# Two bias and remainder steps of VectorE placed one unit earlier, and the maxima's parts transposed from a 128-column tile

## The chip, the cores and the metric

One core of a Trainium2 chip runs the whole program. The metric is the device time of one execution in microseconds (us). Engines: PE is TensorE's matmul stream and PEld its weight loads, DVE is VectorE, ACT is ScalarE, POOL is GpSimd, SP is SyncE, whose queue issues every DMA of this kernel. A run is stated by its median; the trace comes from one profiled execution.

## The reference

x has shape 32 x 512 x 256 (batches, tokens, channels), float32. For each batch:

```python
xn  = layernorm(x)                               # no scale, no shift
c   = xn @ W_dkv.T                               # 64 latents
q   = (xn @ W_dq.T @ W_uq.T)  as 16 heads of 16
a_h = softmax(causal((q_h @ k_eff_h) @ c.T / 4)) # 16 heads, 512 x 512
y_h = a_h @ c @ v_eff_h
x1  = x + concat(y_h)
out = x1 + tanh(layernorm(x1) @ weight @ aux_weight1 @ aux_weight2 + bias)
```

## The kernel before

Weights are folded once: the three of the feed-forward part become `wf`, and keys and values come from the 128-row product `downT`. After that the work is a software pipeline written out by hand. The outer loop runs over the batches k = 0 to 31, the inner one over steps s = 0 to 3; a step takes a group of four heads. Each engine has its own function `step(k, s, par)`, and the order of its calls is the order of the engine's queue. Engines meet by semaphores alone. In step n = 4k+s the engines work on several groups at once:

- **Scores and maxima** of group n+2. TensorE writes the lower triangle of the score blocks in ten units (`scores`, line 800; 128 to 512 columns a matmul) into the two halves of `s_ps`. VectorE (`unit`, line 593) reads each unit, masks it and writes row maxima to `mx`. A unit on TensorE waits until the unit two before it has been read (`s_read`, line 797). Units 0, 2, 5 and 7 are one block of 512 columns, units 1, 3, 6 and 8 are 384 and 128 columns, units 4 and 9 are 256 and 256.
- **The maxima as rows** of group n+1. GpSimd (`negate`) splits each maximum into three bfloat16 parts in `nm`, 16 columns each, so 48 columns. TensorE transposes them (fill `M`, line 745) into the bank `sh_ps`, ScalarE copies rows 0 to 47 out (`nmT`), and a DMA puts them under the queries, so that the transposed scores come out with the maximum subtracted. `M` stands behind unit 4 of every step, ahead of unit 5 (`FILLS`, place (s, 2, 0)).
- **Transposed scores** of group n (lines 782 and 787), five pairs a step, and ScalarE's exponentials of them (line 498).
- **Outputs** of group n-1 (line 817, float32 matmuls whose weights have 32 columns), ScalarE's copy `yT`, the transpose back (fill `Y`, line 750) and VectorE's `normalise` behind its unit 6.

Fills share the bank `sh_ps`: TensorE starts one when the copy of the fill before has emptied it. Between them stands the rest, in the bank `pv_ps`:

- **Projections for the next batch** (`project`, line 719): queries p0 in step 0 and p2 in step 1, behind unit 5; keys p1 and p3 behind unit 8. ScalarE copies each to bfloat16 (`high`, line 470, semaphore `hi_ok`), VectorE takes the float32 remainder (`remainder`, line 580, semaphore `rest_ok`), ScalarE rounds it (`mid`), GpSimd takes what then remains (`low`). A projection waits on TensorE until the remainder of the one before is done. A queries' remainder stands behind VectorE's unit 6, ahead of `normalise`; a keys' remainder behind unit 0 of the next step.
- **The feed-forward product of the batch before** (`last_products`, line 767) in steps 2 and 3, half behind unit 5 and half behind unit 7. VectorE adds the bias (`add_bias`, line 616, tile `hb`) behind unit 8, then ScalarE takes the tanh and GpSimd adds the residual.

The moved calls issue no DMA. In the step of SP's queue stand the load of the residual, the DMA of the maxima, twelve DMAs of the parts in steps 0 and 2, the load of x in step 1 and the stores in step 3.

Of the kernel before, what the change touches and what calls it, by code (L numbers as in the profile page):

```python
# [6 lines left out]
BF16 = mybir.dt.bfloat16  # L7
# [3 lines left out]
P = 128  # L11
# [32 lines left out]
def block_kernel(nc, x, w_down, w_uq, w_uqT, w_uk, w_dq, w_uv, w_oT, w_1T, w_a1, w_a2, bias, out):  # L44
# [52 lines left out]
    with ExitStack() as ctx:  # L97
        def sb(name, shape, dt=F32):
            return ctx.enter_context(nc.sbuf_tensor(name, shape, dt))
# [47 lines left out]
        NM = HQ * NT  # L147
        mx = sb("mx", [P, NQ, NM])
        scrap = sb("scrap", [P, 2, T], BF16)
        nm = sb("nm", [P, 2, 3, NM], BF16)  # L150
        nr = sb("nr", [P, 2, 2, NM])
        nmT = sb("nmT", [3 * NM, 2, P], BF16)
        probs = [sb(f"probs{i}", [P, 2, T]) for i in range(RING)]
# [195 lines left out]
        @block.gpsimd  # L349
        def _(pool):  # L350
            passed = pool_passed

            def prelude():
                for t in (wk, wv, wq, ident, ident_b, causal, after):
                    nc.gpsimd.memset(t[:], 0.0)
                nc.gpsimd.memset(half[:], -0.5).then_inc(tri0, 1)
                pool.wait_ge(tri0, 1)
                for t in (ident, ident_b):
                    nc.gpsimd.affine_select(out=t[:], in_=t[:], compare_op=ALU.not_equal, fill=1.0, base=0,
                                            pattern=[[-1, P]], channel_multiplier=1)  # L360
                nc.gpsimd.affine_select(out=after[:], in_=after[:], compare_op=ALU.is_ge, fill=MASKED, base=0,
                                        pattern=[[0, 2], [1, P]], channel_multiplier=-1).then_inc(tri0, 1)
                tri = causal[:, T - P:T]
                pool.wait_ge(tri0, 2)
                nc.gpsimd.affine_select(out=tri, in_=tri, compare_op=ALU.is_ge, fill=MASKED, base=0,
                                        pattern=[[-1, P]], channel_multiplier=1).then_inc(consts, 1)
                pool.wait_ge(consts, 1)
                norm1(0)
                for f in range(2):
                    pool.sem_inc(xo_out[f], 16)  # L370
                pool.wait_ge(filled, fill_no(-2, 0, "A xT1") + 1)
                norm1(1)

            def norm(b, src, into, mean_var, done, chain, ok, tmp):
                ve_, rstd_, shift_, nshift_ = tmp
                wait_apart(pool, done, b + 1, passed)
                nc.gpsimd.tensor_scalar(ve_[:], mean_var[:, :, 1], 1.0, EPS, ALU.mult, ALU.add)\
                    .then_inc(chain, 1)
                pool.wait_ge(chain, b * 4 + 1)
                nc.gpsimd.tensor_tensor(rstd_[:], ve_[:], half[:], ALU.pow).then_inc(chain, 1)  # L380
                pool.wait_ge(chain, b * 4 + 2)
                nc.gpsimd.tensor_tensor(shift_[:], mean_var[:, :, 0], rstd_[:], ALU.mult).then_inc(chain, 1)
                wait_apart(pool, chain, b * 4 + 3, passed)
                nc.gpsimd.tensor_scalar(nshift_[:], shift_[:], -1.0, 1.0, ALU.mult, ALU.mult)\
                    .then_inc(chain, 1)
                wait_apart(pool, chain, b * 4 + 4, passed)
                for t in range(NT):
                    last = nc.gpsimd.tensor_scalar(into[:, t, :], src[:, t, :], rstd_[:, t:t + 1],  # L388
                                                   nshift_[:, t:t + 1], ALU.mult, ALU.add)
                last.then_inc(ok, 1)  # L390

            def norm1(b):
                norm(b, xin, xn, mv, mv1, pool1, xn_ok, (ve, rstd, shift, nshift))

            def norm2(b, par):
                norm(b, x1[par], xn2, mv2, mv2_ok, pool2, xn2_ok, (ve2, rstd2, shift2, nshift2))

            def low(b, p):
                which, g = p % 2, p // 2
                pool.wait_ge(mid_ok, b * 4 + (p + 1))  # L400
                nc.gpsimd.tensor_tensor(part[which][2][:, g, :], rest[which][:], part[which][1][:, g, :],  # L401
                                        ALU.subtract).then_inc(low_ok, 1)

            def negate(n, s):
                i = s % 2
                m = mx[:, s, :]
                wait_apart(pool, s_read, n * UNITS + UNITS, passed)
                nc.gpsimd.tensor_scalar(nm[:, i, 0], m, -1.0, 1.0, ALU.mult, ALU.mult).then_inc(neg, 1)  # L408
                pool.wait_ge(neg, n * 5 + 1)
                nc.gpsimd.tensor_tensor(nr[:, i, 0], m, nm[:, i, 0], ALU.add).then_inc(neg, 1)  # L410
                wait_apart(pool, neg, n * 5 + 2, passed)
                nc.gpsimd.tensor_scalar(nm[:, i, 1], nr[:, i, 0], -1.0, 1.0, ALU.mult, ALU.mult)\
                    .then_inc(neg, 1)
                pool.wait_ge(neg, n * 5 + 3)
                nc.gpsimd.tensor_tensor(nr[:, i, 1], nr[:, i, 0], nm[:, i, 1], ALU.add).then_inc(neg, 1)
                wait_apart(pool, neg, n * 5 + 4, passed)
                nc.gpsimd.tensor_scalar(nm[:, i, 2], nr[:, i, 1], -1.0, 1.0, ALU.mult, ALU.mult)\
                    .then_inc(neg, 1)

            def add_residual(k, s, par):  # L420
                to, q = slot(par, s, -1)
                at = x1[to][:, :, HQ * HS * q:HQ * HS * (q + 1)]
                if q == 0:
                    pool.wait_ge(r_in, k * 16 + 16)
                pool.wait_ge(emptied, fill_no(k, s, f"Y {s}") + 1)
                nc.gpsimd.tensor_tensor(at, at, yb[:, (s + 1) % 2], ALU.add).then_inc(x1_ok, 1)  # L426

            def add_ffn(b, f, par):
                pool.wait_ge(th_ok, b * 2 + (f + 1))
                pool.wait_ge(xo_out[f], b * 16 + 16)  # L430
                nc.gpsimd.tensor_tensor(xo[:, f], x1[par][:, 2 * f:2 * f + 2, :], hb[:, f], ALU.add)\  # L431
                    .then_inc(xo_ok, 1)

            def step(k, s, par):
                a, d = jobs(k)
                n = k * 4 + s
                if runs(k, s, 1):
                    negate(n + 1, (s + 1) % NQ)
                if s == 0 and has_batch(k + 2):
                    norm1(k + 2)  # L440
                if a and s in (1, 2):
                    low(k + 1, 2 * s - 2)
                    low(k + 1, 2 * s - 1)
                if d and s == 1:
                    norm2(k - 1, 1 - par)
                if d and s == 3:
                    add_ffn(k - 1, 0, 1 - par)
                if runs(k, s, -1):
                    add_residual(k, s, par)
                if d and s == 3:  # L450
                    add_ffn(k - 1, 1, 1 - par)

            def tail():
                norm2(NB - 1, (NB - 1) % 2)
                add_ffn(NB - 1, 0, (NB - 1) % 2)
                add_ffn(NB - 1, 1, (NB - 1) % 2)

            programme(pool, prelude, step, tail)
# [92 lines left out]
        def _(dve):  # L551
# [88 lines left out]
            def step(k, s, par):  # L640
                a, d = jobs(k)
                ahead = has_batch(k + 2) and not (known(k) and k < 0)
                for i in range(UNITS):
                    if runs(k, s, 2):
                        unit(k * 4 + (s + 2), (s + 2) % NQ, i)
                    if a and s in (1, 2) and i == 0:
                        remainder(k + 1, 2 * s - 1)
                    if a and s < 2 and i == 6:
                        remainder(k + 1, 2 * s)
                    if i == 6 and runs(k, s, -1):  # L650
                        normalise(k, s)
# [9 lines left out]
                        stats1(k + 2, [2, 3])  # L661
                    if ahead and (s, i) == (0, 2):
                        aggregate(k + 2, stats, stat1, mv, mv1)
                    if d and s > 1 and i == 8:
                        add_bias(k - 1, s - 2)

            def tail():
# [9 lines left out]
        def _(pe):  # L677
# [44 lines left out]
            def fill(k, s, name, halves):  # L722
# [19 lines left out]
                        last = mm(to[:, C * t:C * (t + 1)], downT[:, at:at + P], wv[:], start=True, stop=True)  # L742
                elif name[:1] == "M":
                    wait_apart(pe, neg, (k * 4 + (s + 1)) * 5 + 5, pe_passed)
                    last = nc.tensor.transpose(sh_bf[0:3 * NM, 0:P],  # L745
                                               nm[:, (s + 1) % 2].rearrange("p i m -> p (i m)"), ident_b[:])
                elif name[:1] == "Y":
                    pe.wait_ge(yT_ok, k * 4 + s)
                    for t in range(NT):
                        last = nc.tensor.transpose(to[:, P * t:P * (t + 1)], yT[:, (s + 1) % 2, P * t:P * (t + 1)],  # L750
                                                   ident[:])
                else:
                    if i == 0:
                        pe.wait_ge(xn2_ok, NB if known(k) and k == NB + 1 else k)
                    for t in range(NT):
                        last = nc.tensor.transpose(to[:, P * t:P * (t + 1)], xn2[:, t, P * i:P * (i + 1)],
                                                   ident[:])
# [151 lines left out]
```

## Time and profile before

| | |
|---|---|
| median of 3 runs | 1617.5 us (1616.1 to 1617.6) |
| profiled execution | 1616.15 us |
| its span | 1614.3 us |
| mean granted clock of TensorE | 0.991 |
| PE / DVE / ACT / POOL busy | 95% / 73% / 64% / 43% of the span |
| scores units and transposes of `nm` | 1280 and 128 |

The span is what the instructions cover; the execution's time holds 1.85 us more. Starts are in us from the span's start. TensorE pipelines: a matmul of bfloat16 that starts at one time lets the next start long before its own modelled end, so on PE the distance between two starts is the cost, not the length of a row. On the timeline, rows with x2 or x4 merge neighbours of one line.

### The profile page before, as it was taken

How to read it: one execution, taken by the hardware profiler on the slowest of the kernel's cores; microseconds unless marked ns; L12 is line 12 of the kernel's file. 1: busy time of each engine (PE TensorE's matmuls, PEld its weight loads, DVE VectorE, ACT ScalarE, POOL GpSimd, SP SyncE). 2: the span in 40 equal slices, each digit the busy share in tenths (PEclk: the TensorE clock that was granted, in tenths of full speed). 3: DMA queues.
4: the chain of work that ended last, by engine and by line, in shares of the span. 5: the costliest groups of instructions: out<-in, count | busy, mean ns of one | idle time of the engine just before them, and what ended most of it. 6: DMA issues, size and time to landing. Idle time of an engine off the chain costs nothing.

```text
span 1614.3 us, 34758 instructions
## 1 busy us (share of the span) xinstructions
PE 1533.7 (95%) x11802; PEld 902.6 (56%) x11802; DVE 1185.1 (73%) x5070; ACT 1034.2 (64%) x1441; POOL 691.5 (43%) x1484
## 2 busy tenths in 40 slices
PE   6999999999999999999999999999999999999995
PEld 3455555555555555555555555555555555565553
DVE  5777777777777777777777777777777777777771
ACT  2666666666666666666666666666666666666653
POOL 2344444444444444444443444443435443445332
PEclk8999999999999999999999999999999999999997
DMA  6234333333333333333333333243334243333220
GB/s 163 83 91 112 92 101 101 99 94 106 92 103 99 98 101 100 97 95 108 91 109 93 97 97 113 84 116 93 93 100 111 81 119 91 96 101 92 75 68 27
DMA packets 171316, 156.70 MB, mean 97 GB/s; under 512 B 21830, under 2 KB 171142, under 8 KB 171142
## 3 DMA queue, kind: packets, MB, share of 16 engines
q1 hardware_dynamic: 171142, 154.50, 33.9%
q8 instruction: 95, 1.56, 0.4%
q14 instruction: 79, 0.65, 0.1%
HBM read 35.32 MB, written 16.78 MB: 32 GB/s over the span
## 4 chain that ended last, share of the span: by engine, by line
PE 76%; DVE 16%; issue 4%; ACT 3%; POOL 1%; DMA 0%; SPq 0%; POOLq 0%; DVEq 0%
PE pv_ps L817 18%; PE s_ps L800 16%; PE st_ps L787 13%; DVE scrap L593 9%; PE pv_ps L767 7%; PE st_ps L782 5%; PE sh_ps L738 4%; PE pv_ps L719 3%; PE sh_ps L742 3%; DVE qrest L580 2%; PE sh_ps L734 2%; PE sh_ps L750 2%; DVE yb L606 2%; PE sh_ps L745 1%; DVE hb L616 1%
## 5 line engine op out<-in xcount | busy, mean ns | idle before, releaser
L593 DVE CUSTOM_DVE_ANT_0 scrap<-s_ps,causal 128x512 bf16<-128x512 f32 (+3 forms) x2048 | 905.0, 485 | 370.2 <-PE s_ps L800 366.2
L498 ACT ACTIVATE probs<-st_ps 128x1024 f32<-128x1024 f32 x640 | 653.6, 1021 | 222.3 <-PE st_ps L787 219.4
L800 PE MATMUL s_ps<-ks,qs 96*128 96x512 bf16 (+3 forms) x2048 | 479.9, 303 | 49.5 <-DVE mx L593 39.1
L787 PE MATMUL st_ps<-qs,ks 99*128 99x512 bf16 (+3 forms) x2048 | 442.7, 299 | 0.0
L782 PE MATMUL st_ps<-after,ident_b 128*128 128x256 bf16 (+1 forms) x1280 | 322.0, 252 | 0.6 <-ACT probs L498 0.6
L800 PEld LDWEIGHTS s_ps<-ks,qs 96*128 96x128 bf16 x2048 | 175.0, 97 | 235.0 <-DVE mx L593 144.2
L817 PE MATMUL pv_ps<-probs,vv 128*32 128x512 f32 (+3 forms) x4096 | 302.2, 435 | 1.7 <-ACT probs L498 1.1
L787 PEld LDWEIGHTS st_ps<-qs,ks 99*128 99x128 bf16 x2048 | 200.9, 98 | 119.6 <-issue 31.1
L426 POOL TENSOR_TENSOR x<-x,yb 128x256 f32<-128x256 f32 x128 | 92.8, 725 | 396.2 <-DVE yb L606 396.2
L817 PEld LDWEIGHTS pv_ps<-probs,vv 128*32 128x32 f32 x4096 | 125.8, 109 | 199.7 <-issue 176.5
L503 ACT ACTIVATE yT<-pv_ps 128x512 f32<-128x512 f32 x128 | 76.4, 597 | 196.1 <-PE pv_ps L817 196.1
L593 DVE DVE_READ_ACCUMULATOR2_ANT mx<- 128x1 f32 x2048 | 169.7, 83 | 0.0
L401 POOL TENSOR_TENSOR kpart<-krest,kpart 128x512 bf16<-128x512 f32 x62 | 71.8, 1158 | 179.9 <-ACT kpart L475 179.9
L782 PEld LDWEIGHTS st_ps<-after,ident_b 128*128 128x128 bf16 x1280 | 124.4, 97 | 38.1 <-issue 22.6
L767 PE MATMUL pv_ps<-wf,xn2T 128*128 128x256 f32 x504 | 131.4, 383 | 0.7 <-ACT xn2T L464 0.7
L431 POOL TENSOR_TENSOR xo<-x,hb 128x512 f32<-128x512 f32 x64 | 81.6, 1275 | 82.2 <-ACT hb L507 82.2
L767 PEld LDWEIGHTS pv_ps<-wf,xn2T 128*128 128x128 f32 x504 | 96.8, 193 | 12.7 <-ACT xn2T L464 1.1
L408 POOL TENSOR_SCALAR nm<-mx 128x16 bf16<-128x16 f32 x128 | 26.0, 203 | 132.2 <-DVE mx L593 132.2
L750 PE MATMUL sh_ps<-ident,yT 128*128 128x128 f32 x512 | 77.5, 274 | 0.8 <-ACT yT L503 0.8
L401 POOL TENSOR_TENSOR qpart<-qrest,qpart 128x512 bf16<-128x512 f32 x62 | 72.1, 1163 | 0.0
L388 POOL TENSOR_SCALAR xn<-xin,rstd,nshift 128x256 f32<-128x256 f32 x128 | 69.4, 555 | 3.3
L388 POOL TENSOR_SCALAR xn<-x,rstd,nshift 128x256 f32<-128x256 f32 x128 | 69.3, 555 | 3.3
(102 smaller groups left out, 1555.2 us busy)
## 6 DMA issues: line engine op xcount, KB each, us to landing
qs<-qpart SPq DMA_DIRECT2D x384, 128.0 KB, 2.4
ks<-kpart SPq DMA_DIRECT2D x384, 128.0 KB, 2.4
xin<-x SPq DMA_DIRECT2D x32, 512.0 KB, 3.6
x<-x SPq DMA_DIRECT2D x32, 512.0 KB, 4.1
out<-xo SPq DMA_DIRECT2D x64, 256.0 KB, 2.3
qs<-nmT SPq DMA_DIRECT2D x128, 12.0 KB
wa<-w_a SPq DMA_DIRECT2D x2, 256.0 KB, 3.5
woT<-w_oT SPq DMA_DIRECT2D x1, 256.0 KB, 3.3
```

The costliest lines, as they stand in the source:

```text
L388: last = nc.gpsimd.tensor_scalar(into[:, t, :], src[:, t, :], rstd_[:, t:t + 1], nshift_[:, t:t + 1], ALU.mult, ALU.add)
L401: nc.gpsimd.tensor_tensor(part[which][2][:, g, :], rest[which][:], part[which][1][:, g, :], ALU.subtract).then_inc(low_ok, 1)
L426: nc.gpsimd.tensor_tensor(at, at, yb[:, (s + 1) % 2], ALU.add).then_inc(x1_ok, 1)
L431: nc.gpsimd.tensor_tensor(xo[:, f], x1[par][:, 2 * f:2 * f + 2, :], hb[:, f], ALU.add)\
L498: nc.scalar.activation(probs[p_slot(par, s, 0, u)][:], st_ps[:, (s + u) % 2, :, :], ACT.Exp, scale=SCALE).then_inc(exp_ok, 1)
L593: last = nc.vector.tensor_tensor_reduce(scrap[:, i % 2, at:at + w], s_ps[:, i % 2, at:at + w], causal[:, T - w:T], 1.0, MASKED, ALU.add, A ...
L750: last = nc.tensor.transpose(to[:, P * t:P * (t + 1)], yT[:, (s + 1) % 2, P * t:P * (t + 1)], ident[:])
L767: last = mm(to[:, C * t:C * (t + 1)], xn2T[:, c, at:at + P], wf[:, c, :], start=c == 0, stop=c == CT - 1)
L782: mm(at_diagonal, ident_b[:], after[:, 0:masks, :], start=True, stop=False, skip_group_check=True)
L787: last = mm(to[:, at:at + T - P * j], ks[par][0:K_ST, h, P * j:P * (j + 1)], qs[par][0:K_ST, h, P * j:], start=False, stop=True, skip_grou ...
L800: last = mm(s_ps[:, i % 2, at:at + P * (j + 1)], qs[to][0:ROWS, h, P * j:P * (j + 1)], ks[to][0:ROWS, h, 0:P * (j + 1)], start=True, stop= ...
L817: last = mm(pv_ps[32 * hh:32 * (hh + 1), P * j:T], vv[vp][:, j, HQ * q + hh, :], probs[p_slot(par, s, -1, u)][:, b, at:at + T - P * j], st ...
```

## The change

There are three edits. VectorE's `add_bias` is called behind unit 7 instead of unit 8. The queries' `remainder` is called behind unit 5 instead of unit 6. The tile `nm` has 128 columns for each of its two halves instead of 48; GpSimd zeroes it in its prelude and still writes the first 48, and the transpose takes all 128.

```diff
-        nm = sb("nm", [P, 2, 3, NM], BF16)
+        nm = sb("nm", [P, 2, P], BF16)
...
-                for t in (wk, wv, wq, ident, ident_b, causal, after):
+                for t in (wk, wv, wq, ident, ident_b, causal, after, nm):
...
-                nc.gpsimd.tensor_scalar(nm[:, i, 0], m, -1.0, 1.0, ALU.mult, ALU.mult).then_inc(neg, 1)
+                nc.gpsimd.tensor_scalar(nm[:, i, 0:NM], m, -1.0, 1.0, ALU.mult, ALU.mult).then_inc(neg, 1)
...
-                    if a and s < 2 and i == 6:
+                    if a and s < 2 and i == 5:
                         remainder(k + 1, 2 * s)
...
-                    if d and s > 1 and i == 8:
+                    if d and s > 1 and i == 7:
                         add_bias(k - 1, s - 2)
...
-                    last = nc.tensor.transpose(sh_bf[0:3 * NM, 0:P],
-                                               nm[:, (s + 1) % 2].rearrange("p i m -> p (i m)"), ident_b[:])
+                    last = nc.tensor.transpose(sh_bf[:, 0:P], nm[:, (s + 1) % 2], ident_b[:])
```

## Rows read from the trace of the kernel before

**Rows 1.** Windows view, one batch: busy PE, PEld, DVE, ACT, POOL; clock; DMA; GB/s.
```profile
814.20:862.90 48.70, 47.26 (x369) 27.93 (x368) 36.76 (x158) 32.22 (x46) 21.65 (x46) 1.00 0.35 100
```

**Rows 2.** The page's chain of work that ended last, by engine.
```profile
PE 76%; DVE 16%; issue 4%; ACT 3%; POOL 1%; DMA 0%; SPq 0%; POOLq 0%; DVEq 0%
```

**Rows 3.** Timeline of TensorE around M, steps 2 and 3: start, us, instruction, [idle].
```profile
801.86 0.24 PE L745 MATMUL sh_ps<-ident_b,nm 128*48 128x128 bf16 x1
...
813.89 0.38 PE L800 MATMUL s_ps<-ks,qs 96*128 96x256 bf16 x2
814.20 0.24 PE L745 MATMUL sh_ps<-ident_b,nm 128*48 128x128 bf16 x1
814.37 0.39 PE L800 MATMUL s_ps<-ks,qs 96*128 96x512 bf16 x1
```

**Rows 4.** Timeline of TensorE around the outputs, step 3.
```profile
809.95 0.38 PE L800 MATMUL s_ps<-ks,qs 96*128 96x512 bf16 x1
810.26 2.36 PE L817 MATMUL pv_ps<-probs,vv 128*32 128x512 f32 x32
812.56 0.39 PE L800 MATMUL s_ps<-ks,qs 96*128 96x384 bf16 x2
812.79 0.61 PE L734 MATMUL sh_ps<-ident,xn 128*128 128x128 f32 x4
```

**Rows 5.** Timeline of ScalarE: copies in steps 2, 3 and 0.
```profile
801.21 0.59 ACT L464 ACTIVATE xn2T<-sh_ps 128x512 f32<-128x512 f32 x1
...
813.43 0.60 ACT L464 ACTIVATE xnT<-sh_ps 128x512 f32<-128x512 f32 x1
...
828.09 0.60 ACT L470 ACTIVATE qpart<-pv_ps 128x512 bf16<-128x512 f32 x1 [0.45 <-PE pv_ps L719]
```

**Rows 6.** The groups view: weight loads of M and of the feed-forward product.
```profile
L767 PEld LDWEIGHTS pv_ps<-wf,xn2T 128*128 128x128 f32 x504 | 96.8, 193 | 12.7 <-ACT xn2T L464 1.1 <-ACT yT L503 0.2
L745 PEld LDWEIGHTS sh_ps<-ident_b,nm 128*48 128x48 bf16 x128 | 12.6, 99 | 31.6 <-issue 13.9 <-ACT xn2T L464 10.6 <-ACT xnT L464 7.0
```

**Rows 7.** Timeline of VectorE, end of step 2: unit 7's end, unit 8, bias sum, unit 9's end.
```profile
806.12 0.08 DVE L593 DVE_READ_ACCUMULATOR2_ANT mx<- 128x1 f32 x1
806.61 0.56 DVE L593 CUSTOM_DVE_ANT_0 scrap<-s_ps,causal 128x384 bf16<-128x384 f32 x1 [0.40 <-PE s_ps L800]
...
807.30 0.69 DVE L616 TENSOR_TENSOR hb<-pv_ps,bias_b 128x512 f32<-128x512 f32 x1
...
808.59 0.08 DVE L593 DVE_READ_ACCUMULATOR2_ANT mx<- 128x1 f32 x1
```

**Rows 8.** Timeline of TensorE: units 0 and 1 of step 3, then of step 0.
```profile
807.44 0.39 PE L800 MATMUL s_ps<-ks,qs 96*128 96x512 bf16 x1
808.73 0.39 PE L800 MATMUL s_ps<-ks,qs 96*128 96x384 bf16 x2 [0.90 <-DVE mx L593]
...
819.88 0.38 PE L800 MATMUL s_ps<-ks,qs 96*128 96x512 bf16 x1 [0.19 <-DVE mx L593]
...
821.08 0.39 PE L800 MATMUL s_ps<-ks,qs 96*128 96x384 bf16 x2
```

**Rows 9.** Timeline of VectorE, unit 8 of step 3.
```profile
818.95 0.56 DVE L593 CUSTOM_DVE_ANT_0 scrap<-s_ps,causal 128x384 bf16<-128x384 f32 x1 [0.39 <-PE s_ps L800]
```

**Rows 10.** Timeline of VectorE, step 0: units 6 and 7.
```profile
828.92 0.56 DVE L593 CUSTOM_DVE_ANT_0 scrap<-s_ps,causal 128x384 bf16<-128x384 f32 x1 [0.84 <-PE s_ps L800]
...
830.84 0.68 DVE L593 CUSTOM_DVE_ANT_0 scrap<-s_ps,causal 128x512 bf16<-128x512 f32 x1
```

**Rows 11.** Timeline of TensorE, step 0: queries' projection and what follows, unit 8, unit 9.
```profile
826.97 1.02 PE L719 MATMUL pv_ps<-downT,wq 128*128 128x512 f32 x2
827.84 0.27 PE L782 MATMUL st_ps<-after,ident_b 128*128 128x256 bf16 x1
...
830.05 0.38 PE L800 MATMUL s_ps<-ks,qs 96*128 96x384 bf16 x2
...
831.59 0.39 PE L800 MATMUL s_ps<-ks,qs 96*128 96x256 bf16 x2
```

More of the change, by code:

```diff
@@ L407, in negate @@
                 wait_apart(pool, s_read, n * UNITS + UNITS, passed)
-                nc.gpsimd.tensor_scalar(nm[:, i, 0], m, -1.0, 1.0, ALU.mult, ALU.mult).then_inc(neg, 1)
+                nc.gpsimd.tensor_scalar(nm[:, i, 0:NM], m, -1.0, 1.0, ALU.mult, ALU.mult).then_inc(neg, 1)
                 pool.wait_ge(neg, n * 5 + 1)
-                nc.gpsimd.tensor_tensor(nr[:, i, 0], m, nm[:, i, 0], ALU.add).then_inc(neg, 1)
+                nc.gpsimd.tensor_tensor(nr[:, i, 0], m, nm[:, i, 0:NM], ALU.add).then_inc(neg, 1)
                 wait_apart(pool, neg, n * 5 + 2, passed)
-                nc.gpsimd.tensor_scalar(nm[:, i, 1], nr[:, i, 0], -1.0, 1.0, ALU.mult, ALU.mult)\
+                nc.gpsimd.tensor_scalar(nm[:, i, NM * 1:NM * 2], nr[:, i, 0], -1.0, 1.0, ALU.mult, ALU.mult)\
                     .then_inc(neg, 1)
                 pool.wait_ge(neg, n * 5 + 3)
-                nc.gpsimd.tensor_tensor(nr[:, i, 1], nr[:, i, 0], nm[:, i, 1], ALU.add).then_inc(neg, 1)
+                nc.gpsimd.tensor_tensor(nr[:, i, 1], nr[:, i, 0], nm[:, i, NM * 1:NM * 2], ALU.add).then_inc(neg, 1)
                 wait_apart(pool, neg, n * 5 + 4, passed)
-                nc.gpsimd.tensor_scalar(nm[:, i, 2], nr[:, i, 1], -1.0, 1.0, ALU.mult, ALU.mult)\
+                nc.gpsimd.tensor_scalar(nm[:, i, NM * 2:NM * 3], nr[:, i, 1], -1.0, 1.0, ALU.mult, ALU.mult)\
                     .then_inc(neg, 1)
```

## The prediction

> **What bounds the kernel now.** I read the granted clock first, then the chain of waits, then one batch on the timelines of TensorE and VectorE side by side, because the kernel repeats itself: the transposes of `nm` of one step lie 48.7 us apart from batch to batch. In such a batch TensorE is busy 47.26 of 48.70 us at a granted clock of 1.00 (2.4 GHz), VectorE 36.76, ScalarE 32.22, GpSimd 21.65, and the DMA engines are used to 0.35 [rows 1]. The chain has 76% on TensorE and 16% on VectorE [rows 2]. So TensorE sets the pace, VectorE takes over for short stretches, and an edit is worth what it takes from the distances between the starts of TensorE's matmuls. The reader is to look for two things: places where TensorE waits for VectorE to read a unit (ends of steps 2 and 3, and unit 9 of steps 0 and 1), and places where a matmul starts later than the columns of the one before explain.
>
> **The transpose of 128 columns (M).** First what a column costs. Unit 3 of step 3 has 384 and 128 columns in two matmuls and the next thing starts 0.23 us later, 812.56 to 812.79, though that next thing is a fill with waits of its own [rows 4]. So 512 columns cost 0.23, and 128 cost 0.06. Around M in step 3, unit 4 (also 512 columns) starts at 813.89, M at 814.20, unit 5 at 814.37 [rows 3]: 0.48 us for what by columns is 0.23 + 0.06 = 0.29. There is 0.08 too much in front of M and 0.11 too much behind it. What distinguishes M? It waits on semaphores, but so does the fill at 812.79, at no price. It is the one matmul here besides the outputs whose weights have fewer than 128 columns, 48 against 32. And the outputs pay the same in front: the unit ahead of them starts at 809.95, has 512 columns, and they start at 810.26, 0.08 late [rows 4]. I take it that going from weights of 128 columns to fewer and back costs 0.08 + 0.11 = 0.19, and that both go when M has 128.
>
> The Trainium skill, "TensorEngine Tiling (Array Packing)", section Key Properties, says that changing the tiling mode drains the engine; both rows agree with it. Against the change speaks "TensorE: Matmul & The Clock Gate", section LDWEIGHTS: a weight load takes time by its columns, P / 1.2 ns, so M's load would grow by an estimated 67 ns. By the same page's Fast Weight Load, 128 columns of a type other than float32 load about twice as fast, which would take that back. The load rule alone would turn M's part into a loss; it is a rival below.
>
> Where the 0.19 is on the path: in steps 0, 1 and 3 all of it. In step 2 M waits for ScalarE's copy of the fill before, which ends at 801.21 + 0.59 = 801.80, and M starts at 801.86 [rows 3, 5]; the 0.08 in front is hidden there and 0.11 remains. Step 3 is close to the same: its copy ends at 814.03 [rows 5] and lets M go at 814.09, while the columns let it go at 814.12, so the 0.08 is had in full but no more. Sum: 96 x 0.19 + 32 x 0.11 = 21.8 us. Bounds: +0 if the cause is another; lengthening is the rival's price. Behind M VectorE sits idle before unit 6 (0.84 us in step 0 [rows 10]), so an earlier unit 5 or 6 is taken up at once, and all that follows in the step is ordered by TensorE; the saving is not given back. ScalarE's copy of M still moves 48 rows, and GpSimd's three writes have the same 16 columns. The zeroing of `nm` stands once in GpSimd's prelude, ahead of `consts`; it happens once, I count it at 0, and a few tenths of a us would be the most.
>
> **The bias sum behind unit 7.** End of step 2: VectorE ends unit 7 so that it could go on at 806.12, but unit 8 arrives only at 806.61 (0.49 idle). Then unit 8 to 807.30, the bias sum 0.60, unit 9 until 808.59 + 0.08 [rows 7]. TensorE's unit 1 of step 3 needs unit 9 read: it starts at 808.73, 0.06 behind that, having idled 0.90 [rows 8]. With the bias sum at 806.12 it lies in the idle time: it ends for the queue at 806.72, unit 8 starts 0.11 later than now, unit 9 ends 0.49 earlier, and unit 1 starts at 808.24. TensorE's unit 0, which needs unit 8 read, moves from 807.44 to 807.55, and with its 0.23 is done by 807.78, well before 808.24. The bias sum's input is there: between the product's second half and the end of unit 8 TensorE still runs pair 4 of the transposed scores (1536 columns, 0.66 us at the rate above) and unit 8 (0.23), and unit 8 is at hand at 806.61, so the product was by 805.72, 0.40 before the new slot. Gain 0.49, in the 30 batches in which step 2 has both a bias sum and units: 14.7 us.
>
> Step 3 has the same shape and another end. Unit 8 starts at 818.95 after 0.39 idle [rows 9]; with the sum ahead of it it starts about 0.12 later. TensorE's unit 0 of step 0 waits for exactly this unit and moves from 819.88 to 820.00; behind it stands half of the fill `A down`, and unit 1 at 821.08 [rows 8]. That fill needs nearly all of the 1.20 us between, so unit 9's earlier reading gains nothing and up to 0.12 is lost. The 1.20 holds about 0.1 of waiting for unit 9 that now goes; I take a loss of 0.05, 30 x 0.05 = 1.5 us, bounds 0 and 3.6. Downstream, ScalarE's tanh, GpSimd's residual and SP's store come earlier; none of them holds TensorE. Part: 13.2 us, bounds 10 and 16.
>
> **The queries' remainder behind unit 5.** In step 0 its input is ScalarE's copy, 828.09 to 828.69 [rows 5]. With the 0.06 that a semaphore took above, VectorE can start at 828.75. Unit 6 cannot start before 828.92 and VectorE idles 0.84 until then [rows 10]. So the remainder begins 0.17 before unit 6 could, and pushes unit 6 to 829.35. What is queued behind the new wait is unit 6, `normalise` and unit 7; the three and the remainder take the same time in either order, so unit 7 starts at 830.68 instead of 830.84, and TensorE's unit 9, which waits for unit 7 read, at 831.43 instead of 831.59 [rows 11]. The price is on unit 8: it waits for unit 6 read, now at 829.35 + 0.69 + 0.08 = 830.12, so it starts at 830.19 instead of 830.05 [rows 11]. Behind it the keys' projection starts at 830.42; it needed the queries' remainder and stood at 830.40 before. A projection costs 0.87 (826.97 to 827.84 [rows 11]), which leaves unit 9 free at 831.29 to 831.35: VectorE's 831.43 is still what is late, so 0.16 is gained. Step 1 repeats this with the same distances. 62 places x 0.16 = 9.9 us. Bounds: if the projection's 1.19 behind unit 8's columns were all its own work, unit 9 would come 0.02 later than now, -1.2 us; if VectorE were no limit at all, 0.25 x 62 = 15.
>
> **Sum.** 21.8 + 13.2 + 9.9 = 44.9 us, 1.4 us a batch. From the profiled execution's 1616.15 that is 1571.3; the median lies 1.35 higher, so 1572.6; I say 1572.
>
> **Rivals.**
> 1. *The narrow weights are not what M pays for.* Its output is bfloat16 in PSUM, which the outputs' is not, and no row separates the two behind M; the outputs confirm only the part in front. If nothing goes, 1617.5 - 23.1 = 1594.4; if only one side goes, 96 x 0.08 = 7.7 or 128 x 0.11 = 14.1, so 1580 to 1587.
> 2. *M's weight load grows and shows.* Nothing in front hides it when M waits last. The nearest rows are loads of 99 ns for 48 bfloat16 columns and 193 ns for 128 float32 columns [rows 6]: at most 0.094 x 128 = 12 us on top of no gain, 1606. The skill's LDWEIGHTS rule would, as an estimate, make it 9. Against it: the second matmul of unit 3 has a bfloat16 load of 128 columns as well and the two matmuls cost no more than 0.23 [rows 4].
> 3. *The moved calls bring nothing.* TensorE finds another last wait at unit 1 and unit 9: then only M's part, 1617.5 - 21.8 = 1595.7.
> 4. *The remainder plugs VectorE.* Place: the new wait for ScalarE's copy ahead of unit 6, in 62 places. It decides from 0.17 us: if the copy ends later than 828.86 in step 0, unit 6 and behind it TensorE's unit 8 are held, 6.2 us for each 0.1. If one exponential (about 1.02 us) stood between, 62 x 0.86 = 53 us lost against 35 gained elsewhere: 1636, slower. Against it: ScalarE idled 0.45 for the projection before this copy [rows 5], so TensorE and not ScalarE times it, and the order of ScalarE's queue stays.
>
> **How the numbers follow.** Forecast 0.69; rival 1 0.16 (half of it partial); rival 2 0.03; rival 3 0.07; rival 4 0.03, and 0.02 for anything else that ends without a gain. The forecast's own bounds are 1564 to 1580 (remainder 15 instead of 10 and bias 16; or remainder at -1). The range 1565 to 1595 takes in the forecast and rivals 1 and 3 up to their edges. What a measurement of this kernel tells from no change is about 0.2%, 3 us: faster 0.94 (everything but rival 4 and the rest), within it 0.02, slower 0.04.
>
> **What would show it.** A batch of about 47.3 us instead of 48.7. Unit 4 to M 0.23 in step 3 and M to the next start 0.06 in all steps; if still 0.17, the width was not the cause. The bias sum directly behind unit 7 with no idle time ahead of unit 8 in step 2, unit 1 of step 3 some 0.5 sooner after unit 0; in step 3 unit 0 a little later. The queries' remainder ahead of unit 6, starting 0.06 after the copy's end, and TensorE's unit 8 to unit 9 1.24 instead of 1.54. Wrong it would be if TensorE had a wait that these rows do not show and that the shorter batch uncovers, above all on ScalarE's copies between steps, or if M's distances stay.

## The result

| | before | after |
|---|---|---|
| median of the runs | 1617.55 us (1616.1 to 1617.61) | 1571.63 us (1569.59 to 1573.25) |
| profiled execution's span | 1614.3 us | 1568.0 us |
| a batch, from M of step 0 to the next | 48.72 us | 47.29 us |

The ratio is 0.9718, with an interval of 0.9701 to 0.9734. 1572 had been forecast. A batch became 1.43 us shorter, forecast 1.4; about 31 such batches make 44 of the 46 us.

The windows view of one batch of the changed kernel, in the columns of [rows 1], and the page's chain by engine, which answers to [rows 2]:

```profile
791.13:838.42 47.29, 46.40 (x370) 27.82 (x369) 36.68 (x158) 32.05 (x46) 21.70 (x46) 1.00 0.36 103
...
PE 77%; DVE 16%; ACT 3%; issue 2%; POOL 1%; DMA 0%; POOLq 0%; DVEq 0%; ACTq 0%
```

The work of each engine in a batch is the same to within 0.2 us but for PE, whose modelled rows overlap; what shrank is the empty time between. The clock is 1.00 in both. VectorE's share of the chain did not move: it is 16% before and after, and the timelines below show where VectorE still holds TensorE.

M in step 3 and in step 0 of the changed kernel, TensorE's timeline, against [rows 3]. L799 here is line 800 of before:

```profile
790.91 0.38 PE L799 MATMUL s_ps<-ks,qs 96*128 96x256 bf16 x2
791.13 0.22 PE L745 MATMUL sh_ps<-ident_b,nm 128*128 128x128 bf16 x1
791.19 0.38 PE L799 MATMUL s_ps<-ks,qs 96*128 96x512 bf16 x1
...
803.05 0.38 PE L799 MATMUL s_ps<-ks,qs 96*128 96x256 bf16 x2
803.27 0.22 PE L745 MATMUL sh_ps<-ident_b,nm 128*128 128x128 bf16 x1
803.42 0.39 PE L799 MATMUL s_ps<-ks,qs 96*128 96x512 bf16 x1
```

In step 3 unit 4 to M is 0.22 where it was 0.31, and M to unit 5 is 0.06 where it was 0.17. In step 0 the part in front is gone as well, but 0.15 stays behind M. What that is, VectorE's timeline shows in the same place (reading of unit 3, then the queries' remainder, unit 6 and unit 7; against [rows 10]):

```profile
803.28 0.08 DVE L593 DVE_READ_ACCUMULATOR2_ANT mx<- 128x1 f32 x1
...
805.40 0.69 DVE L580 TENSOR_TENSOR qrest<-pv_ps,qpart 128x512 f32<-128x512 f32 x1 [0.54 <-ACT qpart L470]
806.01 0.55 DVE L593 CUSTOM_DVE_ANT_0 scrap<-s_ps,causal 128x384 bf16<-128x384 f32 x1
...
807.32 0.68 DVE L593 CUSTOM_DVE_ANT_0 scrap<-s_ps,causal 128x512 bf16<-128x512 f32 x1
```

Unit 3 is read at 803.36 and unit 5 starts on TensorE at 803.42: a wait of unit 5 on the unit two before it. In the kernel before it was covered by what M cost. There VectorE's last row of unit 3 in step 0 ends at 826.58, 0.17 ahead of unit 5 at 826.75, where 0.06 would have done:

```profile
826.50 0.08 DVE L593 DVE_READ_ACCUMULATOR2_ANT mx<- 128x1 f32 x1
```

So only 0.11 could be had there in front of M and behind it together, and the kernel before already showed it. The remainder starts 0.03 behind ScalarE's copy, which runs from 804.77 to 805.37. TensorE's units 8 and 9 of step 0, against [rows 11]:

```profile
806.83 0.39 PE L799 MATMUL s_ps<-ks,qs 96*128 96x384 bf16 x2
807.06 1.08 PE L719 MATMUL pv_ps<-downT,wk 128*128 128x512 f32 x2
808.07 0.39 PE L799 MATMUL s_ps<-ks,qs 96*128 96x256 bf16 x2
```

1.24 from unit 8 to unit 9 instead of 1.54, and unit 8 itself 0.11 later. And the end of step 2: VectorE's unit 7 end, bias sum, the first part of unit 8 and unit 9's end, against [rows 7]; then TensorE's units 0 and 1, against [rows 8]:

```profile
830.92 0.08 DVE L593 DVE_READ_ACCUMULATOR2_ANT mx<- 128x1 f32 x1
830.92 0.69 DVE L616 TENSOR_TENSOR hb<-pv_ps,bias_b 128x512 f32<-128x512 f32 x1
831.53 0.55 DVE L593 CUSTOM_DVE_ANT_0 scrap<-s_ps,causal 128x384 bf16<-128x384 f32 x1
...
832.90 0.08 DVE L593 DVE_READ_ACCUMULATOR2_ANT mx<- 128x1 f32 x1
```

```profile
832.35 0.39 PE L799 MATMUL s_ps<-ks,qs 96*128 96x512 bf16 x1 [0.21 <-DVE mx L593]
833.04 0.39 PE L799 MATMUL s_ps<-ks,qs 96*128 96x384 bf16 x2 [0.30 <-DVE mx L593]
```

No idle time is left between unit 7 and the bias sum, nor between it and unit 8. TensorE goes from unit 0 to unit 1 in 0.69 instead of 1.29. It still waits there: unit 0's columns cost 0.22, so 0.47 of the 0.69 is waiting.

Compared matmul by matmul (medians over the batches), the two traces differ by 0.01 us or more at these places only. Each number is how much later (+) or sooner (-) a matmul starts behind the one in front of it than in the kernel before:

```
unit 5 behind M, steps 0, 1, 2, 3       -0.02  -0.02  -0.10  -0.11
M itself (the part in front), 0, 1, 3   -0.09  -0.09  -0.09
unit 8, steps 0 and 1                   +0.12  +0.11
keys' projection behind it (both parts) -0.15  -0.15
unit 9, steps 0 and 1                   -0.16  -0.16
unit 0 at the end of steps 2 and 3      +0.11  +0.11
unit 1 behind it                        -0.60  -0.12
```

### The profile page after: what moved, and what is told of

Read it like the earlier page. It is cut to its first block, busy times and chain, and to the rows that moved or that the text cites. A ratio compares the mean times of both kernels' runs of the same rounds, so it can differ in the third digit from the quotient of the medians.

```text
span 1568.0 us, 34759 instructions
## 1 busy us (share of the span) xinstructions
PE 1503.9 (96%) x11802; PEld 898.0 (57%) x11802; DVE 1182.1 (75%) x5070; ACT 1028.8 (66%) x1441; POOL 693.4 (44%) x1485
## 4 chain that ended last, share of the span: by engine, by line
PE 77%; DVE 16%; ACT 3%; issue 2%; POOL 1%; DMA 0%; POOLq 0%; DVEq 0%; ACTq 0%
PE pv_ps L816 19%; PE s_ps L799 16%; PE st_ps L786 13%; DVE scrap L593 10%; PE pv_ps L719 7%; PE st_ps L781 5%; PE sh_ps L738 4%; PE pv_ps L766 4%; PE sh_ps L742 3%; DVE hb L616 2%; PE sh_ps L734 2%; PE sh_ps L749 2%; DVE yb L606 2%; ACT yT L503 1%; ACT xn2T L464 1%
## 5 line engine op out<-in xcount | busy, mean ns | idle before, releaser
L799 PE MATMUL s_ps<-ks,qs 96*128 96x512 bf16 (+3 forms) x2048 | 475.2, 302 | 33.2 <-DVE mx L593 31.6
L799 PEld LDWEIGHTS s_ps<-ks,qs 96*128 96x128 bf16 x2048 | 172.3, 97 | 222.1 <-DVE mx L593 129.1
```

The source lines that it names most:

```text
L799: last = mm(s_ps[:, i % 2, at:at + P * (j + 1)], qs[to][0:ROWS, h, P * j:P * (j + 1)], ks[to][0:ROWS, h, 0:P * (j + 1)], start=True, stop= ...
```

## The experiments

**Each edit alone.** Three kernels each make one of the edits on the kernel before.

```diff
# bias_only                                  # rem_only
-    if d and s > 1 and i == 8:              -    if a and s < 2 and i == 6:
+    if d and s > 1 and i == 7:              +    if a and s < 2 and i == 5:
# m_only: nm of 128 columns, zeroed in the prelude; its transpose takes all of them
```

> Only the tile nm of 128 columns and its transpose; both VectorE calls stand where they stood before. Theory A (as predicted, nothing else in the way): 96 x 0.19 + 32 x 0.11 = 21.8 us less than before, M to unit 5 is 0.06 in all four steps. Theory B (in steps 0 and 1 unit 5 is held by VectorE's read of unit 3, which the prediction missed): the part in front of M goes in steps 0, 1 and 3 (3 x 0.09), behind M 0.11 in steps 2 and 3 and only 0.02 in steps 0 and 1: 0.53 a batch, 17 us less, 1600.5. Rival (the width is not the cause and the gain is the other two edits'): 1617.

> Only the bias sum behind unit 7, in steps 2 and 3. Predicted: 0.49 less at step 2's end, 0.05 more at step 3's: 13 us less than before. From the trace after: 0.49 and 0.01 less, 15 us less, 1602.5. If the three edits help each other, less than that.

> Only the queries' remainder behind unit 5. Predicted 62 x 0.16 = 10 us less than before; from the trace after 62 x 0.19 = 12 us less, 1605.6. Rival (it plugs VectorE, and pays only because M is shorter as well): no gain or a loss, 1617 or more.

The three ran on one chip, beside a before of 1617.81 us:

| kernel | median | ratio (interval) | us less | batch | less per batch |
|---|---|---|---|---|---|
| `m_only` | 1599.13 | 0.9894 (0.9877 to 0.9910) | 18.7 | 48.18 | 0.54 |
| `bias_only` | 1603.02 | 0.9909 (0.9894 to 0.9924) | 14.8 | 48.21 | 0.51 |
| `rem_only` | 1605.22 | 0.9924 (0.9909 to 0.9939) | 12.6 | 48.33 | 0.39 |
| sum of the three | | | 46.1 | | 1.44 |
| all together | 1571.63 | 0.9718 (0.9701 to 0.9734) | 45.9 | 47.29 | 1.43 |

The edits add up; none needs another. `m_only` falls on theory B (0.53 a batch forecast, 0.54 measured) and not on the 21.8 of the prediction, which is 0.68 a batch. Its step 0, TensorE's timeline, without the other two edits:

```profile
817.17 0.38 PE L799 MATMUL s_ps<-ks,qs 96*128 96x256 bf16 x2
817.39 0.22 PE L745 MATMUL sh_ps<-ident_b,nm 128*128 128x128 bf16 x1
817.54 0.39 PE L799 MATMUL s_ps<-ks,qs 96*128 96x512 bf16 x1
```

M to unit 5 is 0.15 here too, so it is not the remainder's move that keeps it there. `rem_only` did not plug VectorE without M's help: rival 4's mechanism cost 0.11 at unit 8 there, where 0.14 had been counted, and no more.

**The bias sum in step 3 only.**

```diff
-                    if d and s > 1 and i == 8:
+                    if d and s > 1 and i == (8 if s == 2 else 7):
```

> The bias sum behind unit 7 in step 3 only; in step 2 behind unit 8 as before. Predicted: 1.5 us more than before (0.05 in each of 30 batches, bounds 0 and 3.6), since unit 0 of step 0 comes 0.11 later. From the trace after: 0.01 less a batch, no change. Rival (both steps share the gain): 7 us less.

1616.37 us, ratio 0.9988 (0.9979 to 0.9998), beside 1617.81; a batch 48.70 instead of 48.72. Compared with the kernel before, unit 0 comes 0.11 later and unit 1 0.12 sooner behind it, net 0.01 us. So step 3's half of that edit is worth about 0.02 us a batch, and the 14.8 us come from step 2. The predicted loss of 0.05 a batch did not come either.

**What M paid for.** Three kernels on the changed one; every other line is the changed kernel's.

```diff
-  last = nc.tensor.transpose(sh_bf[:, 0:P], nm[:, (s + 1) % 2], ident_b[:])
# cols96 (cols64 with 64)
+  last = nc.tensor.transpose(sh_bf[0:96, 0:P], nm[:, (s + 1) % 2, 0:96], ident_b[:])
# f32out; ScalarE's copy reads sh_ps in place of sh_bf
+  last = mm(sh_ps[0:3 * NM, 0:P], nm[:, (s + 1) % 2, 0:3 * NM], ident_b[:], start=True, stop=True)
```

> The changed kernel, but M takes 96 of the tile's 128 columns as weights. Theory drain (the price is for leaving the array's full-width mode, and 96 columns are still in it): as the changed kernel, 1571.6, unit 4 to M 0.22. Theory load (only weights of all 128 columns load fast enough to pass unseen): the price is back, 0.53 a batch, 17 us more, 1588.5.

> The changed kernel, but M takes 64 of the 128 columns as weights. Both theories of the width: the price is back, 17 us more than the changed kernel, 1588.5, unit 4 to M 0.31 and M to unit 5 0.17. If it costs nothing, the price belongs to something else than a narrow load.

> The changed kernel, but M is a plain matmul of 48 columns with the identity into float32, so that neither the transpose mode nor a bfloat16 output is there. Theory width: 17 us more than the changed kernel, 1588.5. Rival (the bfloat16 output or the transpose mode was what cost): as the changed kernel, 1571.6.

M in step 3, TensorE's timeline, of `cols96`, then `cols64`, then `f32out`:

```profile
794.31 0.38 PE L799 MATMUL s_ps<-ks,qs 96*128 96x256 bf16 x2
794.53 0.22 PE L745 MATMUL sh_ps<-ident_b,nm 128*96 128x128 bf16 x1
794.59 0.38 PE L799 MATMUL s_ps<-ks,qs 96*128 96x512 bf16 x1
```

```profile
802.72 0.38 PE L799 MATMUL s_ps<-ks,qs 96*128 96x256 bf16 x2
803.03 0.24 PE L745 MATMUL sh_ps<-ident_b,nm 128*64 128x128 bf16 x1
803.21 0.39 PE L799 MATMUL s_ps<-ks,qs 96*128 96x512 bf16 x1
```

```profile
800.33 0.38 PE L800 MATMUL s_ps<-ks,qs 96*128 96x256 bf16 x2
800.64 0.24 PE L745 MATMUL sh_ps<-ident_b,nm 128*48 128x128 bf16 x1
800.80 0.39 PE L800 MATMUL s_ps<-ks,qs 96*128 96x512 bf16 x1
```

| kernel | M's weight columns, output | unit 4 to M | M to unit 5 | M to unit 5 in step 2 | batch | median |
|---|---|---|---|---|---|---|
| changed | 128, bfloat16 | 0.22 | 0.06 | 0.07 | 47.29 | 1571.63 |
| `cols96` | 96, bfloat16 | 0.22 | 0.06 | 0.09 | 47.32 | 1574.37 |
| `cols64` | 64, bfloat16 | 0.31 | 0.18 | 0.18 | 47.86 | 1591.72 |
| `f32out` | 48, float32 | 0.31 | 0.17 | 0.17 | 47.83 | 1589.90 |
| before | 48, bfloat16 | 0.31 | 0.17 | 0.17 | 48.72 | 1617.55 |

The distances are medians over the batches, of step 3 where no step is named, so they can differ by 0.01 from the rows.

The ratios to before are 0.9736 (0.9721 to 0.9750), 0.9839 (0.9824 to 0.9854) and 0.9833 (0.9817 to 0.9850). `f32out` rules out the output's type and the transpose mode: rival 1 falls. `cols64` keeps the wide tile, so its layout is not what paid either. `cols96` rules out that the load had to be of all 128 columns: in front of M and behind it the price appears at 64 and 48 columns and not at 96.

The rows of the weight loads show what the price consists of. M's load in step 3, of the kernel before, `cols64`, `cols96` and the changed kernel (PEld, one row of each):

```profile
814.20 0.10 PEld L745 LDWEIGHTS sh_ps<-ident_b,nm 128*48 128x48 bf16 x1 [0.21 <-ACT xnT L464]
803.03 0.11 PEld L745 LDWEIGHTS sh_ps<-ident_b,nm 128*64 128x64 bf16 x1 [0.21 <-ACT xnT L464]
794.50 0.12 PEld L745 LDWEIGHTS sh_ps<-ident_b,nm 128*96 128x96 bf16 x1
791.09 0.10 PEld L745 LDWEIGHTS sh_ps<-ident_b,nm 128*128 128x128 bf16 x1
```

With 48 and 64 columns the load starts together with M (814.20, 803.03), and the load for unit 5 only together with unit 5. With 96 and 128 columns M's load starts 0.04 ahead of M, while unit 4 still runs, and that for unit 5 starts together with M. So next to narrow weights the loads no longer run ahead under the matmul before.

The Trainium skill, "TensorEngine Tiling (Array Packing)", names column tiles of 128, 64 and 32 (section Available Configurations) and says that changing the tiling mode drains the engine (section Key Properties). The boundary between 64 and 96 columns fits that. But the page speaks of modes that are chosen, and no row here names a mode or a drain: that this is the reason is not shown.

The loads also differ in length: 99 ns for 48 columns, 106 for 64, 121 for 96, and 95 for 128 (medians of the four kernels). The 0.03 us by which the batch of `cols96` is longer lies in one place, behind M of step 2, where M and its load wait for ScalarE's copy and nothing hides the load. TensorE's M and unit 5 there, in the changed kernel and in `cols96`:

```profile
826.76 0.23 PE L745 MATMUL sh_ps<-ident_b,nm 128*128 128x128 bf16 x1
826.83 0.38 PE L799 MATMUL s_ps<-ks,qs 96*128 96x512 bf16 x1
```

```profile
782.85 0.26 PE L745 MATMUL sh_ps<-ident_b,nm 128*96 128x128 bf16 x1
782.94 0.38 PE L799 MATMUL s_ps<-ks,qs 96*128 96x512 bf16 x1
```

That makes about 1 us in all. The rest of the 2.7 us between the two medians is not in the batches.

**Who holds unit 5 in steps 0 and 1.** Two kernels give VectorE more to do at the head of unit 3's reading there.

```diff
# pad_after                                  # probe_after
+  if i == 3 and q >= 2:                     +  if i == 3 and q >= 2:
+      nc.vector.memset(pad[:], 0.0)         +      nc.vector.bn_aggr(padm[:], pads[:])
   for hh, j, at in unit_parts(i):              for hh, j, at in unit_parts(i):
```

> The changed kernel with one small memset (128 x 16) on VectorE at the head of unit 3's reading in steps 0 and 1, behind its wait. Theory B (unit 5 of TensorE waits there for unit 3 read, with no slack left): every ns of the memset shows on TensorE between M and unit 5, 62 places x its 0.06 to 0.1 us = 4 to 6 us more. Rival (M itself still costs 0.15 there): VectorE has slack and nothing is lost until it is used up, 1571.6.

`pad_after`: 1574.23 us, ratio 0.9732 (0.9718 to 0.9747), a batch 47.30. It decided nothing, because the memset took no time from VectorE: in its timeline the memset of 0.07 us and the reading start together.

```profile
807.44 0.54 DVE L596 CUSTOM_DVE_ANT_0 scrap<-s_ps,causal 128x384 bf16<-128x384 f32 x1 [1.65 <-issue]
807.46 0.07 DVE L593 MEMSET pad<- 128x16 f32 x1
```

> The changed kernel with one more aggregation of statistics (about 0.075 us in the queue) on VectorE at the head of unit 3's reading in steps 0 and 1; the memset of pad_after ran beside the read and took none of VectorE's time. Theory B (unit 5 waits there for unit 3 read): TensorE goes from M to unit 5 0.22 instead of 0.15 later, 62 x 0.075 = 4.7 us more than the changed kernel. Rival (the 0.15 is M's own): nothing between M and unit 5 changes, 0 more.

`probe_after`: 1575.77 us, ratio 0.9742 (0.9729 to 0.9756), a batch 47.43. Step 0 on TensorE (L804 is the units' line, L750 that of M):

```profile
806.25 0.22 PE L750 MATMUL sh_ps<-ident_b,nm 128*128 128x128 bf16 x1
806.47 0.39 PE L804 MATMUL s_ps<-ks,qs 96*128 96x512 bf16 x1
```

0.22 instead of 0.15 in step 0, and likewise in step 1; compared with the changed kernel matmul by matmul, these two places (+0.07 each) are the only ones that differ. 31 x 0.135 us make 4.2; the median is 4.1 us higher, but so close an agreement is partly luck, since the median of `pad_after`, whose batch is 0.01 longer, lies 2.6 us higher. The timeline shows theory B: in steps 0 and 1 unit 5 waits for VectorE's reading of unit 3.

**Two moves that the trace after points to.**

```diff
# fill_in_wait: the fill between units 0 and 1 of step 3, where TensorE waits 0.47
-    (3, 0, 1, "A xT0")
+    (3, 0, 0, "A xT0")
# m2_late: M of step 2 behind unit 5 and the product's half
-    (2, 2, 0, "M 2")
+    (2, 2, 1, "M 2")
```

> The changed kernel with the fill A xT0 ahead of unit 1 of step 3 instead of behind it. In the changed kernel TensorE idles 0.47 between units 0 and 1 there, waiting for unit 9 read; the fill costs 0.44 and waits for nothing late. Theory (VectorE's read of unit 9 is still what unit 1 waits for, and behind it TensorE alone sets the pace): 30 x 0.44 = 13 us less, 1558.5. Rival (what comes behind, outputs or exponentials, is held by something else): the time comes back as a wait within the step, 1571.6.

> The changed kernel with M of step 2 behind unit 5 and the first half of the product, instead of ahead of unit 5. M waits there for ScalarE's copy and TensorE idles 0.22. Theory: unit 5 comes 0.22 sooner, M is free of its wait, 32 x 0.22 = 7 us less, 1564.6. Rival (the rows' DMA or the next fill then comes late): no gain or a loss.

> Both of these moves on the changed kernel. If they are as independent as the three edits were: 13 + 7 = 20 us less than the changed kernel, 1551.5.

`fill_in_wait`: 1561.76 us, ratio 0.9654 (0.9638 to 0.9670), a batch 46.85. Units 0, the fill and unit 1 on TensorE:

```profile
784.46 0.39 PE L799 MATMUL s_ps<-ks,qs 96*128 96x512 bf16 x1 [0.21 <-DVE mx L593]
784.69 0.60 PE L734 MATMUL sh_ps<-ident,xn 128*128 128x128 f32 x4
785.15 0.39 PE L799 MATMUL s_ps<-ks,qs 96*128 96x384 bf16 x2
```

Unit 0 to unit 1 is 0.69 as in the changed kernel, with 0.44 of work in it, and none of it comes back: 0.44 a batch, as expected. The median fell by 9.9 us instead of 13. In the profiled execution part of what is missing lies at the beginning: the tenth M starts at 146.3 us, and at 141.2 in the changed kernel. Of the first 60 us the mean granted clock was 0.91 in the changed kernel and 0.86 here (windows view, same columns):

```profile
0.00:60.00 60.00, 43.12 (x200) 21.84 (x201) 38.97 (x149) 20.61 (x31) 19.21 (x57) 0.91 0.52 137
```

```profile
0.00:60.00 60.00, 43.10 (x143) 20.84 (x144) 34.88 (x130) 16.18 (x25) 16.94 (x51) 0.86 0.46 122
```

More of that stretch ran at 1.2 instead of 2.4 GHz, and 143 instead of 200 matmuls were done. The clock alone does not explain the beginning, though: `both` below had 0.86 as well and reached its tenth M at 143.6, and `pad_after` had 0.91 and reached it only at 145.9. What else sets it was not tried.

`m2_late`: 1569.58 us, ratio 0.9704 (0.9691 to 0.9717), a batch 47.23, 0.065 less instead of 0.22. Unit 5 follows unit 4 after 0.22 instead of 0.51, so the idle time in front of M is gone. But the product behind unit 5 starts at 781.92, 0.32 behind unit 5, whose columns cost 0.22. Its operand `xn2T` is written by the same ScalarE copy that M had waited for. The product's start and M on TensorE, its loads on PEld, and that copy:

```profile
781.92 1.10 PE L766 MATMUL pv_ps<-wf,xn2T 128*128 128x256 f32 x4
782.86 0.22 PE L745 MATMUL sh_ps<-ident_b,nm 128*128 128x128 bf16 x1
```

```profile
781.89 0.73 PEld L766 LDWEIGHTS pv_ps<-wf,xn2T 128*128 128x128 f32 x4 [0.30 <-issue]
```

```profile
781.19 0.59 ACT L464 ACTIVATE xn2T<-sh_ps 128x512 f32<-128x512 f32 x1
```

The copy ends at 781.78, the first load starts 0.11 behind it and the product another 0.03 later. In the changed kernel that load starts 0.2 ahead of the product, under unit 5. The late load costs 0.10 in front of the product and 0.08 inside it (0.94 until M instead of 0.86), together nearly all of the 0.16 that is missing. The wait was not M's alone, only M was the first to meet it, and the expectation had named no such wait.

`both`: 1558.72 us, ratio 0.9635 (0.9622 to 0.9648), a batch 46.78, 0.51 less than the changed kernel's (0.44 + 0.065). It is the fastest version here, 12.9 us below the changed kernel, where 20 had been expected: the two moves add up, but `m2_late` brings a third of what it was counted for.

## Why the prediction was right

- **What bounds it.** TensorE with short stretches of VectorE: the edits changed only distances on TensorE, and each of them alone gave what it gave in company.
- **M, 21.8 us forecast, 18.7 measured.** The cause was the right one, the width of M's weights, and so was the part in front (0.09 in steps 0, 1 and 3, hidden in step 2). Mis-sized is the part behind M, "in steps 0, 1 and 3 all of it": in steps 0 and 1 only 0.02 of the 0.11 came. The step took for granted that nothing waits between M and unit 6. Unit 5 waits for unit 3, and the wait opens 0.15 behind M's new start. 62 x 0.09 = 5.6 us were not had. `m_only` and `probe_after` show it, and the row of VectorE at 826.50 in the kernel before would have.
- **The bias sum, 13.2 forecast, 14.8 measured.** Step 2's 0.49 came as worked out. Step 3's loss of 0.05 was a gain of 0.01: `bias_step3` shows that behind the later unit 0 the waiting for unit 9 that went was as large as the delay (0.12 against 0.11).
- **The remainder, 9.9 forecast, 12.6 measured.** The order of events was the forecast one, with unit 8 0.11 to 0.12 later (0.14 forecast) and unit 9 0.19 sooner (0.16 forecast). The 0.03 are the semaphore from ScalarE to VectorE: 0.03 in the trace after, where 0.06 had been borrowed from one to TensorE.
- **The sum** was 44.9 against 45.9. The errors, -3.1 against +1.6 and +2.7, nearly cancelled, so the closeness of the total is luck in part. A batch says the same with less noise: forecast 0.68 + 0.44 + 0.32 = 1.44, measured 0.54 + 0.51 + 0.39 = 1.44.
- **The bounds.** With the remainder at -1, as the prediction has it, its own terms give 1572.6 + 11.1 = 1583.7 and not 1580. All but rival 4 and the rest is 0.95 and not 0.94. Neither changes the forecast.
- **The rivals.** 1 fell to `f32out` and `cols64`. 2 fell to the changed kernel's own rows: M's load did not grow, 95 ns for 128 columns against 99 for 48. Its mechanism is real, though, and shows in `cols96`, where a load of 121 ns costs 0.03 behind M of step 2. 3 fell to `bias_only` and `rem_only`, 4 to `rem_only`.

## What to carry to other kernels

Lay the trace of TensorE out by the distances between starts and compare each with its columns; what is over names the place, and it may be a wait, or a matmul whose weights have 64 columns or fewer between wider ones. Before counting such an excess as a gain, look for the wait that opens next underneath it: it may have been hidden by the very thing that is removed, and in a ring of two buffers it is the reading of the unit two back. And where an engine must wait, move work with old inputs into the wait; but ask whether the next in line needs the same input, or the wait only changes its name.

## What was not expected

The price of weights of 48 or 64 columns between wider ones on TensorE was 0.09 us in front and 0.11 behind, with bfloat16 and float32 outputs alike. For 96 and 128 columns it was 0, but for 0.03 at 96 columns where the load had nothing to hide under. A small memset on VectorE cost nothing when it stood ahead of a long reading (0.07 us, both started within 0.02), while an aggregation of statistics cost 0.07 in the same place. The load of 128 bfloat16 columns (95 ns) was shorter than that of 96 (121 ns). And the beginning of the program, up to the tenth M, took from 141.2 to 146.3 us in the profiled executions, so that times can differ by several us without any change in the batches; the granted clock of the first 60 us (0.86 to 0.91) goes with only part of that.
